# One scan instruction for two neighbouring state groups in a Mamba kernel on one core

**Profile.** How to read it: one execution, slowest core, us unless ns; L and a number is a source line. 1 busy time by engine, 2 the same in 40 slices (tenths; PEclk the granted TensorE clock), 3 DMA queues, 4 the chain that set the end, 5 groups by cost and what they waited for, 6 DMA issues and landing times. The chain is left out here.

```text
span 364.9 us, 4470 instructions
## 1 busy us (share of the span) xinstructions
PE 227.8 (62%) x1030; PEld 115.3 (32%) x1030; DVE 294.9 (81%) x534; ACT 215.4 (59%) x490; POOL 240.3 (66%) x154
## 2 busy tenths in 40 slices
PE   3976485636957835796777326352416356999990
PEld 2412131102211412231143004120004345998980
DVE  1305699999999999999989999999993545687862
ACT  5677539887569875449976235632420425686871
POOL 0300659999999999599999779982890041243443
PEclk9995589555996565596665555655555559899996
DMA  6419880282391472291085166000003557689810
GB/s 164 117 46 226 199 227 7 41 223 84 120 200 35 116 202 83 78 209 34 10 183 163 58 142 177 0 0 1 7 22 117 210 148 234 193 247 297 265 55 8
DMA packets 26314, 45.13 MB, mean 124 GB/s; under 512 B 3607, under 2 KB 9989, under 8 KB 26288
## 3 DMA queue, kind: packets, MB, share of 16 engines
q1 hardware_dynamic: 24096, 41.89, 42.5%
q0 software_dynamic: 1472, 2.40, 2.2%
q10 hardware_dynamic: 720, 0.56, 0.6%
HBM read 24.61 MB, written 3.90 MB: 78 GB/s over the span
## 5 line engine op out<-in xcount | busy, mean ns | idle before, releaser
L1475 POOL TENSOR_TENSOR cs<-s_sb,c_rep 128x1024 f32<-128x1024 f32 x63 | 147.5, 2354 | 45.1 <-DVE s_sb L1141 44.8
L953 ACT ACTIVATE dA_ps<-delta_x,a_neg 128x512 f32<-128x512 f32 x128 | 86.1, 684 | 62.7 <-DVE s_sb L1141 57.4
L1141 DVE TENSOR_TENSOR_SCAN s_sb<-dA_ps,carry,dbu 128x512 f32<-128x512 f32 x64 | 77.2, 1262 | 0.1
L1141 DVE TENSOR_TENSOR_SCAN s_sb<-dA_ps,dbu 128x512 f32<-128x512 f32 x64 | 73.8, 1204 | 0.9 <-ACT dA_ps L953 0.3
L721 PE MATMUL y_ps<-cs,const_sb 128*32 128x512 f32 x256 | 52.8, 912 | 18.5 <-POOL cs L1475 9.8
L1117 DVE TENSOR_TENSOR dbu<-du_x,b_ps 128x1536 f32<-128x1536 f32 (+1 forms) x31 | 54.1, 1744 | 1.8 <-PE b_ps L703 1.8
L1514 POOL DMA_INDIRECT out<-late,cs x23 | 22.6, 983 | 40.4 <-DVE late L1363 40.1
L703 PE MATMUL b_ps<-bc_parts,selb 96*128 96x512 bf16 x32 | 16.0, 500 | 46.2 <-DVE dbu L1117 44.8
L1463 POOL TENSOR_TENSOR dbu<-du_x,b_rep 128x512 f32<-128x512 f32 x30 | 38.0, 1268 | 1.3 <-DMA b_rep<-bc_dram 0.7
L601 PE MATMUL m_ps<-hT,w_uk 128*128 128x512 f32 x64 | 34.3, 668 | 4.4 <-ACT res_raw L864 4.4
L1486 POOL DMA_INDIRECT xs_dram<-rows,pos x16 | 15.8, 987 | 24.9 <-DVE pos L1205 18.9
(11 more groups left out here) (176 smaller groups left out, 393.3 us busy)
## 6 DMA issues: line engine op xcount, KB each, us to landing
early<-in_w_pack SPq DMA_DIRECT2D x23, 515.0 KB, 4.6
delta_x<-early SPq DMA_DIRECT2D x32, 256.0 KB, 4.9
du_x<-early SPq DMA_DIRECT2D x32, 256.0 KB, 4.9
b_rep<-bc_dram SPq DMA_DIRECT2D x16, 256.0 KB, 3.1
c_rep<-bc_dram SPq DMA_DIRECT2D x16, 256.0 KB, 3.4
cs<-xs_dram SPq DMA_DIRECT2D x23, 65.0 KB, 3.4
x_sb<-in_x SPq DMA_DIRECT2D x4, 256.0 KB, 3.5
xs_dram<-zrow ACTq DMA_DIRECT2D x4, 130.0 KB, 3.8
```

The source lines that it names most:

```text
L953: A(dA_ps[:, G % DA_RING, :], delta_x[:, h, e, :], ACT.Exp, scale=a_neg[:, n:n + 1]).then_inc(s_dA_ready, 1)
L1141: V.tensor_tensor_scan(s_sb[:, G % S_RING, :], dA_ps[:, G % DA_RING, :], dbu[:, b % 2, e, :], init, ALU.mult, ALU.add).then_inc(s_scan_don ...
L1475: G_.tensor_tensor(cs[:, o:o + 2, :], s_sb[:, i:i + 2, :], c_rep[:, q, :].unsqueeze(1).to_broadcast([P, 2, T]), ALU.mult).then_inc(s_cs_po ...
```

**Old kernel.**

| what | us |
|---|---|
| median time | 368.03 |
| profiled execution | 366.7 |
| its span | 364.9 |
| VectorE busy (534 instructions) | 294.9 |
| GpSimd busy | 240.3 |
| TensorE busy | 227.8 |
| ScalarE busy | 215.4 |
| the 128 scans, busy | 151.0 (73.8 + 77.2) |
| VectorE busy in 35 to 90 / 90 to 150 / 150 to 208 / 208 to 271 us | 51.71 / 59.64 / 56.31 / 62.33 |
| GpSimd busy in the same | 45.58 / 57.35 / 54.61 / 49.35 |
| VectorE waiting for a decay, 35 to 271 us | 0.3 |
| GpSimd waiting for a scan, 35 to 271 us | 44.8, of which 26.2 once, for its first |

**Task.**

```python
delta = jax.nn.softplus(dt @ dt_w + dt_b)
A = -jnp.exp(A_log)
dA = jnp.exp(jnp.einsum('bld,dn->bldn', delta, A))
dBu = jnp.einsum('bld,bln->bldn', delta * u, Bm)

def step(s, inp):
    dA_t, dBu_t, C_t = inp
    s = dA_t * s + dBu_t
    y = jnp.einsum('bdn,bn->bd', s, C_t)
    return (s, y)
...
y = jnp.transpose(ys, (1, 0, 2)) + u * D
y = y * jax.nn.silu(res)
return y @ out_w + x
```

**Change tried.** Two neighbouring groups, which lie side by side in `dA_ps`, `dbu` and `s_sb`, are scanned by one instruction over 1024 columns. So that the state of the first does not run into the second, column 0 of the second group's decays is zero: it is written once in slots 1 and 3, and each later decay of an odd group writes columns 1 to 511 alone. In chunks 1 and 3 the carried state of the second group has to come in by another way: ScalarE computes the decay of its first token into `decay0`, and adds decay times carry to the first column of its dBu. The number of slots and the places of the pieces stay as they are. The first block's products are made two at a time ahead of the scan.

```diff
--- before.py
+++ after.py
@@ -170,6 +170,7 @@
         dbu = sb("dbu", [P, 2, NE4, T])
         s_sb = sb("s_sb", [P, S_RING, T])
         carry = sb("carry", [P, GROUPS])
+        decay0 = sb("decay0", [P, GROUPS])
         cs = sb("cs", [P, P_RING, T])
         st = sb("st", [P, TT, 6])
         mv = sb("mv", [P, TT, 2])
@@ -306,6 +307,9 @@
         s_dbu_pool = sem("dbu_pool")
         s_scan_done = sem("scan_done")
         s_carry_done = sem("carry_done")
+        s_decay0 = sem("decay0_ready")
+        s_dbu0 = sem("dbu0_ready")
+        s_edge_zero = sem("edge_zero")
         s_cs_pool = sem("cs_pool")
         s_cs_dve = sem("cs_dve")
         s_ysum_done = sem("ysum_done")
@@ -950,7 +954,23 @@
                 elif G == 0:
                     act.wait_ge(s_dt_parts, H)
                 n = G % GROUPS
-                A(dA_ps[:, G % DA_RING, :], delta_x[:, h, e, :], ACT.Exp, scale=a_neg[:, n:n + 1]).then_inc(s_dA_ready, 1)
+                if G % 2 == 0:
+                    A(dA_ps[:, G % DA_RING, :], delta_x[:, h, e, :], ACT.Exp, scale=a_neg[:, n:n + 1]).then_inc(s_dA_ready, 1)
+                    return
+                A(dA_ps[:, G % DA_RING, 1:T], delta_x[:, h, e, 1:T], ACT.Exp, scale=a_neg[:, n:n + 1]).then_inc(s_dA_ready, 1)
+                if g % CPB == 0:
+                    return
+                done = GROUPS // 2 * (g // CPB * (CPB - 1) + g % CPB - 1) + n // 2
+                if done >= GROUPS // 2:
+                    act.wait_ge(s_dbu0, done - GROUPS // 2 + 1)
+                A(decay0[:, n:n + 1], delta_x[:, h, e, 0:1], ACT.Exp, scale=a_neg[:, n:n + 1]).then_inc(s_decay0, 1)
+                act.wait_ge(s_decay0, done + 1)
+                if e < n_on_dve(b):
+                    act.wait_ge(s_dbu_dve, n_dbu_dve(b + 1))
+                else:
+                    act.wait_ge(s_dbu_pool, n_dbu_pool(b + 1))
+                o = dbu[:, b % 2, e, 0:1]
+                A(o, carry[:, n:n + 1], ACT.Identity, scale=decay0[:, n:n + 1], bias=o).then_inc(s_dbu0, 1)
 
             def keep_state(b):
 
@@ -1016,6 +1036,10 @@
             y_start(0)
             hT_copy(1)
             act.wait_ge(s_aneg_ready, 2)
+            act.wait_ge(s_res_ready, 1)
+            act.wait_ge(s_dt_parts, H)
+            for r in (1, 3):
+                A(dA_ps[:, r, 0:1], zeros[:, 0:1], ACT.Copy).then_inc(s_edge_zero, 1)
             for G in range(NG):
                 g, s = G // GROUPS, G % GROUPS
                 decay(G)
@@ -1119,27 +1143,35 @@
 
             def scan(G):
 
+                if G % 2:
+                    return
                 b, e = G // NE4, G % NE4
                 g, n = G // GROUPS, G % GROUPS
-                dve.wait_ge(s_dA_ready, G + 1)
-                if b == 0:
-                    dve.wait_ge(s_dbu_dve, e + 1)
-                elif e < n_on_dve(b):
-                    dve.wait_ge(s_dbu_dve, n_dbu_dve(b + 1))
-                else:
-                    dve.wait_ge(s_dbu_pool, n_dbu_pool(b + 1))
+                dve.wait_ge(s_dA_ready, G + 2)
+                if G < DA_RING:
+                    dve.wait_ge(s_edge_zero, 2)
+                for i in (e, e + 1):
+                    if b == 0:
+                        dve.wait_ge(s_dbu_dve, i + 1)
+                    elif i < n_on_dve(b):
+                        dve.wait_ge(s_dbu_dve, n_dbu_dve(b + 1))
+                    else:
+                        dve.wait_ge(s_dbu_pool, n_dbu_pool(b + 1))
                 if G >= S_RING:
-                    c = (G - S_RING) // 2 + 1
-                    dve.wait_ge(s_cs_pool, n_cs_pool(c))
+                    dve.wait_ge(s_cs_pool, n_cs_pool((G - S_RING) // 2 + 1))
                     kept = sum(1 for i in range((G - S_RING) // NE4 + 1) if i // BLOCKS % CPB < CPB - 1)
                     if kept > 0:
                         dve.wait_ge(s_carry_done, kept)
                 init = 0.0
                 if g % CPB:
-                    dve.wait_ge(s_carry_done, BLOCKS * (g // CPB * (CPB - 1) + g % CPB - 1) + n // NE4 + 1)
+                    before = g // CPB * (CPB - 1) + g % CPB - 1
+                    dve.wait_ge(s_carry_done, BLOCKS * before + n // NE4 + 1)
+                    dve.wait_ge(s_dbu0, GROUPS // 2 * before + n // 2 + 1)
                     init = carry[:, n:n + 1]
-                V.tensor_tensor_scan(s_sb[:, G % S_RING, :], dA_ps[:, G % DA_RING, :], dbu[:, b % 2, e, :], init,
-                                     ALU.mult, ALU.add).then_inc(s_scan_done, 1)
+                flat2 = lambda t: t.rearrange("p a t -> p (a t)")
+                k, r = G % S_RING, G % DA_RING
+                V.tensor_tensor_scan(flat2(s_sb[:, k:k + 2, :]), flat2(dA_ps[:, r:r + 2, :]), flat2(dbu[:, b % 2, e:e + 2, :]), init,
+                                     ALU.mult, ALU.add).then_inc(s_scan_done, 2)
 
             def c_times_s_dve(c):
                 dve.wait_ge(s_scan_done, 2 * c + 2)
@@ -1307,8 +1339,9 @@
                 make_du(h)
             for G in range(NG):
                 g, s = G // GROUPS, G % GROUPS
-                if G < NE4:
+                if G < NE4 and G % 2 == 0:
                     dbu_first(G)
+                    dbu_first(G + 1)
                 scan(G)
                 if G == NE4 - 1 or G >= NE4 and G % NE4 == 1:
                     dbu_of(G // NE4 + 1)
```

**Estimate beforehand.** VectorE was taken to bound the changed stage, busy almost throughout between 35 and 271 us. 368.0 - 7.7 (scans saved) + 10.5 (holes less absorbed waits) = 370.8 us; predicted 370.5 us, range 366 to 374.5 us.

**Outcome.** Change in run time: +3.9%.

The changed kernel takes 382.5 us (median of 4 runs, 381.78 to 383.34) against 368.16 us before: a ratio of 1.0392, with a 95% interval of 1.0366 to 1.0417. It is slower by 14.3 us. The profiled execution took 382.37 us and its span is 380.6 us, 15.7 us more than before. (The profiled execution of the kernel before took 366.7 us, a little under its median, so the spans lie further apart than the medians.)

The account below looks back on a forecast made before the run.

Parts of the forecast that it names:

- The direction: Whole kernel: slower by over 0.3%, chance 0.60; within 0.3%, 0.18; faster by over 0.3%, 0.22.
- the main mechanism: Four-slot decay ring handed over in pairs: VectorE idles where ScalarE's other work separates two decays; together about 11.5 us.
- The holes at the SiLU piece: VectorE idle before scan pair 12/13: 2.5 us in each of three chunks, 3.2 us where the correction follows; 8.2 us.
- the RMS piece: ScalarE's 3.67 us between decays 28 and 29: costs 0.6 and about 2 us in two chunks.
- the softplus pieces: ScalarE's softplus work: costs perhaps 1 us.
- The terms as written: Losses: 8.2 us at SiLU, 0.6 and about 2 us between decays 28 and 29, perhaps 1 us at softplus; about 11.5 us.
- the price of the correction: ScalarE's fix of the second group's carried state: two small activations of 0.2 us and their hand-overs, lengthening VectorE's holes.
- The gain of the wide scan: VectorE's scans: the fixed part of 64 of 128 goes, 0.12 us each, 7.7 us, all on the path.
- The credit of 1 us: VectorE's present waits on GpSimd's sums: the new holes absorb some 1 us of them.

**Why the prediction was wrong.**

The forecast was 370.5 us (366 to 374.5), slower than 368.0 us; the kernel takes 382.5 us. The direction and the main mechanism were right, and the sum was too small.

**The main cause is the pairwise hand-over of a decay ring that stayed at four slots, together with the correction in ScalarE's queue.** Before, a decay could follow each single scan; now two decays wait for one pair of scans, and a pair of scans waits for both. Given to the kernel before with its single scans, this hand-over alone brought 367.93 to 375.44 us: +7.5 us. Taking the correction out of the changed kernel brought 382.5 to 376.47 us: -6.0 us. The wide scan, which was to pay for both, brought nothing on balance: the kernel with wide scans and no correction (376.47 us) is not faster than the one with single scans and the same hand-over (375.44 us).

**The holes at the SiLU piece.** The prediction set 2.5 us each in chunks 0 and 2 and 3.2 us in chunk 1, together 8.2 us, because the piece lies between the decays of groups 12 and 13. Measured: 2.50, 2.50 and 3.64 us, 8.6 us. For the RMS piece it said 0.6 and about 2 us: measured 0.62 and 2.14 us. This step was right, within 0.1 us where no correction is involved and 0.44 us short where one is. For the softplus pieces it allowed perhaps 1 us, and no hole stands there; the 0.54 and 0.52 us before the pairs 4/5 and 20/21 of chunk 1 are waits for the correction, and go with it. The terms as written add up to 11.8 us, not 11.5, which changes nothing.

**The step that failed most is the price of the correction.** It was taken as two small activations of 0.2 us and their hand-overs behind the second decay, 0.7 us in the SiLU hole and at most 1.4 us in the RMS hole (about 2 in place of 0.6 us): some 2 us in all, where taking it out brought 6.0 us. The two take 0.28 and 0.39 us, but the larger part is a wait. ScalarE runs in order, and the second activation wants the first column of a product that, for the fourth group of a block, GpSimd makes. ScalarE's timeline in chunk 1 of the changed kernel:

```profile
97.88 0.39 ACT L973 ACTIVATE dbu<-carry,dbu,decay 128x1 f32<-128x1 f32 x1 [1.74 <-POOL dbu L1496]
98.17 0.19 ACT L980 ACTIVATE carry<-s_sb 128x4 f32<-128x4 f32 x1
98.27 0.57 ACT L868 ACTIVATE res_raw<-m_ps 128x512 f32<-128x512 f32 x1
...
106.28 0.39 ACT L973 ACTIVATE dbu<-carry,dbu,decay 128x1 f32<-128x1 f32 x1 [3.71 <-POOL dbu L1496]
```

The copy of `res_raw` stands behind the first wait. In the same kernel TensorE waits for that copy, and GpSimd for TensorE's sum over the states, which stands behind the matmuls that needed the copy:

```profile
98.90 1.64 PE L605 MATMUL m_ps<-hT,w_uk 128*128 128x512 f32 x2 [2.65 <-ACT res_raw L868]
100.47 1.93 PE L725 MATMUL y_ps<-cs,const_sb 128*32 128x512 f32 x8
...
102.61 2.35 POOL L1508 TENSOR_TENSOR cs<-s_sb,c_rep 128x1024 f32<-128x1024 f32 x1 [2.51 <-PE y_ps L725]
104.91 1.27 POOL L1496 TENSOR_TENSOR dbu<-du_x,b_rep 128x512 f32<-128x512 f32 x1
```

GpSimd's next product ends at 106.18 us, and ScalarE, at its next correction since 102.57 us, goes on at 106.28: the wait comes back to the engine that began it. GpSimd waited for that sum 5.6 us in all, and never did so before. With both small activations in the queue but without the wait for the product the kernel took 378.22 us, so about 4.3 of the 6.0 us are this wait. Chunk 1 alone grew by 7.8 us.

**The gain of the wide scan was mis-sized.** The prediction took 0.12 us for each of 64 scans, 7.7 us, from the fixed part of VectorE's product. In the kernel before, four scans without a carry took 4.48 us from their start to the start of the next instruction (63.18 to 67.66 us), and two wide ones take 4.38 us (66.81 to 71.19); with a carry it is 4.72 us (94.51 to 99.23) against 4.51 us (107.27 to 111.78). The rows with a carry, from the kernel before and from the changed one:

```profile
94.51 4.80 DVE L1141 TENSOR_TENSOR_SCAN s_sb<-dA_ps,carry,dbu 128x512 f32<-128x512 f32 x4
99.23 1.72 DVE L1117 TENSOR_TENSOR dbu<-du_x,b_ps 128x1536 f32<-128x1536 f32 x1
...
107.27 4.59 DVE L1173 TENSOR_TENSOR_SCAN s_sb<-dA_ps,carry,dbu 128x1024 f32<-128x1024 f32 x2
111.78 1.73 DVE L1141 TENSOR_TENSOR dbu<-du_x,b_ps 128x1536 f32<-128x1536 f32 x1
```

That is 0.05 and 0.105 us a pair, 5.0 us for 32 pairs of each. The Trainium skill says in "VectorE: DVE Perf Modes", under "The TRN2 errata", that the fixed cost of an instruction is one to be spread by tiles of at least 512 elements; the scans had 512 columns already, and the trace agrees: only 0.05 to 0.1 us was left to save in some 2.3 us.

**Instructions that the prediction didn't look at grew.** The VectorE instructions of chunk 3 other than scans, products and gates together take 13.2 us in the changed kernel, 9.0 us before. The prediction had no term for them. This gives back most of the 5.0 us. VectorE in chunk 3 of the changed kernel:

```profile
244.76 2.68 DVE L1208 SCALAR_TENSOR_TENSOR nmr<-mv,rstd 128x4 f32<-128x4 f32 x1
...
265.19 1.74 DVE L1237 CAST pos<-posf 128x4 uint32<-128x4 f32 x1
266.85 0.15 DVE L1251 COPY cnt_e<-m_ps 128x8 f32<-128x8 f32 x1
267.04 1.23 DVE L1254 TENSOR_TENSOR full<-cnt_e,route_sb 128x120 f32<-128x120 f32 x1
```

and GpSimd in the same stretch:

```profile
245.09 2.33 POOL L1508 TENSOR_TENSOR cs<-s_sb,c_rep 128x1024 f32<-128x1024 f32 x1
...
262.26 4.65 POOL L1508 TENSOR_TENSOR cs<-s_sb,c_rep 128x1024 f32<-128x1024 f32 x2 [2.39 <-DVE s_sb L1173]
266.86 1.27 POOL L1496 TENSOR_TENSOR dbu<-du_x,b_rep 128x512 f32<-128x512 f32 x1
```

The first ends at 247.44 us and GpSimd's instruction at 247.42; `pos` at 266.93 and GpSimd's pair at 266.91; `full` at 268.27 and GpSimd's product at 268.13. In the kernel before, the same three:

```profile
232.79 0.14 DVE L1176 SCALAR_TENSOR_TENSOR nmr<-mv,rstd 128x4 f32<-128x4 f32 x1
...
251.03 0.17 DVE L1205 CAST pos<-posf 128x4 uint32<-128x4 f32 x1
...
251.30 0.28 DVE L1222 TENSOR_TENSOR full<-cnt_e,route_sb 128x120 f32<-128x120 f32 x1
```

The Trainium skill says in "SBUF — State Buffer", under "SBUF: two separate sides", that VectorE and GpSimd share a pair of ports, that whichever starts first, an instruction of GpSimd or one of VectorE in a two-port mode or with two inputs in SBUF, holds the pair to its end, and that the other blocks meanwhile. The common ends in these rows agree; which mode the cast ran in no row shows. Every kernel with the wide scan has the sum of chunk 3 at 13.2 to 13.3 us, and the one with the pairwise hand-over and single scans has 9.05 us, so in this chunk it comes with the wide scan. It is not the wide instruction itself that stretches its neighbours, but where they fall against GpSimd's: with the SiLU and RMS pieces moved the sum of chunk 1 is 5.1 us under the same wide scans, against 8.5 us in the changed kernel and 9.0 us before. No run restores the positions of chunk 3 alone, so its 4.2 us were not isolated.

**The credit of 1 us was wrong in sign.** The holes were to absorb the present waits for the sums over GpSimd's products. VectorE's gates (the products of y with SiLU(res), which need those sums) waited 1.6 us within the scans before, 2.2 us after: the 1.38 us of chunk 2 did go, but 0.99 and 1.16 us came up in chunk 1, and they go when the correction doesn't wait for its product. The start of the first block, where both products of a pair must now stand before the first scan, was left out too: 1.5 us by the second block's first scan.

**What moving the pieces shows, and what it doesn't.** Moving the SiLU and RMS pieces behind the second decay took 5.3 us off (377.16 us), with the correction gone as well 12.7 us (369.81 us, still 0.7% above the kernel before). The move did not bring the 9 us expected of it, since other waits come up: 2.23 us at a gate and 0.96 us at a softplus piece in chunk 2. Part of what it did bring is luck: in chunk 1 the small instructions of VectorE fell from 8.5 us to 5.1 and 4.9 us, as GpSimd happened to stand idle beside some of them. So these two times don't price the holes; the kernel before with the pairwise hand-over alone does, and its small instructions are no longer than before (26.4 against 27.1 us over chunks 1 to 3).

**What to carry to other kernels.**

Before one instruction takes over the work of two, ask what its operands' ring and its producers do: with the slots unchanged the ring is half as deep in steps, and the longest piece of other work between the two operands' producers becomes a hole; here the ordinary timeline of before was enough to size it within 0.1 us where no correction was involved. A small fix-up on an engine that runs in order costs its wait, not its duration: look at what it waits for and at who waits behind it in that queue. Price the fixed part of an instruction from the same instruction back to back, in both of its forms.

**What the runs showed that was not expected.**

An instruction of VectorE over four columns took 0.14 us in chunk 3 of the kernel before and 2.68 us in the changed one, where it ended within 0.02 us of GpSimd's instruction. How these fall can outweigh the change itself: over chunk 1 they sum to 9.0 us before and to 4.9 us with the pieces moved and the correction left out. The scans, which read PSUM and SBUF, show no such stretching: the 32 wide ones without a carry take 2256 to 2291 ns, and those with one 2318 to 2350 ns, with GpSimd busy 58 of the 69 us of chunk 1 and 56 of the 61 us of chunk 2. A start value from a carry column adds 0.06 us to a scan of either width (1198 to 1257 ns, 2282 to 2343 ns by their medians), and 0.06 us to the step between single scans too, so that half of the carry's price went with the second instruction of a pair.
